# A feature-interaction tower: X0 kept by field, five loaded blocks a unit, one store a unit

### Which function is being tuned?

```python
e = stack([tbl_f[ids[:, f]] for f in range(24)], axis=1)        # X0: (512, 24, 16)
X1 = einsum('bfd,bhd,fho->bod', X0, X0, W0.reshape(24, 24, 64))   # (512, 64, 16)
X2 = einsum('bfd,bhd,fho->bod', X0, X1, W1.reshape(24, 64, 64))
X3 = einsum('bfd,bhd,fho->bod', X0, X2, W2.reshape(24, 64, 64))
z = concatenate([X1.sum(2), X2.sum(2), X3.sum(2)], axis=1)       # (512, 192)
h = concatenate([z, dense_ctx], axis=1)                         # (512, 208)
h = maximum(h @ W_top1 + b_top1, 0)                             # 512 wide
h = maximum(h @ W_top2 + b_top2, 0)                             # 256 wide
y = h @ W_top3                                                  # (512, 1)
```

### Which lines change?

X0 lies in DRAM as one row for each of the 24 fields instead of 16 rows of three fields interleaved. `rx` holds two blocks instead of three, since the product of the first two blocks of `ax` uses the same one; two of `ax` span all partitions and the third is loaded in two halves. A unit is stored by one transfer; all loads are issued on SyncE's queue, as seven transfers and one for `x0i`, which now comes in the order that the transpose wants, so that ScalarE's sort of it goes. The order of work on TensorE and ScalarE within a unit is changed, and the stores are issued at other points. The host's packing of the ids and of W0, W1, W2 and of the selection matrix follows the new order of fields and is left out below.

```diff
-SWITCH = 7
+SWITCH = 6
 WARM = 10
 FIRST_STORES = 3
-START_STORES = {0: 3, 1: 4, 6: 9, 7: 10, 8: 11}
-MID_STORES = {4: 7, 5: 8, 8: 12, 9: 13, 10: 14, 11: 15, 12: 16, 13: 17}
-END_STORES = {2: 5, 3: 6}
-PIECES = [1] + [2] * 3 + [4] * 3 + [2] * 11
+EARLY_STORES = {3: 5, 4: 6, 5: 7, 6: 9, 7: 10, 8: 11, 9: 12}
+LATE_STORES = {0: 3, 1: 4, 5: 8, 9: 13, 10: 14, 11: 15, 12: 16, 13: 17}
 UB = max(SIZES)
 NS = UB // 2 * D
 NU = 2 * NS
-U, V, I, J = 8, 16, 3, 4
+U, W, G, I, J = 8, 8, 2, 3, 4
+V = G * W
...
-AXB, RXB, XCB = 4, 3, 6
+AXB, RXB, X0B = 4, 4, 4
...
         def rows_of(u):
-            m = SIZES[u] * I * D
-            return x0_rows[u][0:V * m].rearrange("(v m) -> v m", m=m)
-
-        def store(eng, u, parts=(0, 1)):
+
+            m = SIZES[u] * D
+            return x0_rows[u][0:F * m].rearrange("(f m) -> f m", m=m)
+
+        def store(eng, u):
 
             n = SIZES[u]
-            eng.wait_ge(gathered[u], 16 * I * n // 16)
+            nb = n // BO
+            eng.wait_ge(gathered[u], 16 * I * nb)
             first = STARTS[u] * F // 128
-            src = emb[:, first:first + I * n // 16].rearrange("p (h i) d -> p h (i d)", i=I)
-            dst = rows_of(u).rearrange("(c h a) (b n) -> c (a b) h n", c=2, h=n // 16, b=n)
-            if 0 in parts:
-                eng.dma_start(dst[0], src).then_inc(stored[u], 16)
-            if 1 in parts:
-                eng.dma_start(dst[1][:, :, 0:2 * D], src[:, :, D:3 * D]).then_inc(stored_again[u], 16)
-                eng.dma_start(dst[1][:, :, 2 * D:3 * D], src[:, :, 0:D]).then_inc(stored_again[u], 16)
+            src = emb[:, first:first + I * nb].rearrange("p (i b) d -> p i (b d)", i=I)
+            dst = x0_rows[u][0:F * n * D].rearrange("(i p x) -> p i x", i=I, x=nb * D)
+            eng.dma_start(dst, src).then_inc(stored[u], 16)
+
+        def load_by_v(eng, u):
+
+            m = SIZES[u] * D
+            rows = rows_of(u)
+            for at, first, k in ((slice(0, 64), 0, 0), (slice(64, 128), W, 0), (slice(0, 128), 2 * W, 1)):
+                src = rows[first:first + W].rearrange("(a w) n -> a w n", a=1)
+                eng.dma_start(rx[at, u % RXB, k * m:(k + 1) * m],
+                              src.to_broadcast([(at.stop - at.start) // W, W, m])).then_inc(rx_in[u % RXB], 16)
+
+        def load_by_u(eng, u):
+
+            m = SIZES[u] * D
+            rows = rows_of(u)
+            for i, at, first in ((0, slice(0, 128), 0), (1, slice(0, 128), U),
+                                 (2, slice(0, 64), 2 * U), (2, slice(64, 128), 0)):
+                k = (at.stop - at.start) // W
+                src = rows[first:first + k].rearrange("u (a n) -> u a n", a=1)
+                eng.dma_start(ax[at, u % AXB, i * m:(i + 1) * m], src.to_broadcast([k, W, m]))\
+                    .then_inc(ax_in[u % AXB], 16)
 
         @block.sync
         def _(sp):
             def load(u):
-
-                m = SIZES[u] * I * D
-                rows = rows_of(u)
-                piece = m // PIECES[u]
-                parts = [slice(k * piece, (k + 1) * piece) for k in range(PIECES[u])]
-
-                def by_v():
-                    sp.wait_ge(stored[u], 16)
-                    sp.wait_ge(stored_again[u], 32)
-                    if u >= RXB:
-                        sp.wait_ge(z1_done, u - RXB + 1)
-                    for at in parts:
-                        src = rows[:, at].rearrange("v (a n) -> v a n", a=1).to_broadcast([V, U, piece])
-                        sp.dma_start(rx[:, u % RXB, at], src).then_inc(rx_in[u % RXB], 16)
-
-                def by_u():
-                    sp.wait_ge(stored[u], 16)
-                    if u >= AXB:
-                        sp.wait_ge(z2_done, products(u - AXB, I - 1))
-                    for at in parts:
-                        src = rows[0:U, at].rearrange("(a u) n -> a u n", a=1).to_broadcast([V, U, piece])
-                        sp.dma_start(ax[:, u % AXB, at], src).then_inc(ax_in[u % AXB], 16)
-
-                if u == 0:
-                    by_u()
-                    by_v()
-                else:
-                    by_v()
-                    by_u()
-                if u >= XCB:
-                    sp.wait_ge(x0_sorted, u - XCB + 1)
-                q = SIZES[u] // GB
-                sp.dma_start(x0c[0:q * U, u % XCB].rearrange("p b i d -> p (b i d)"),
-                             rows[0:U].rearrange("u (q n) -> q u n", q=q)).then_inc(x0c_in[u % XCB], 16)
+                sp.wait_ge(stored[u], 16)
+                if u >= RXB:
+                    sp.wait_ge(z1_done, u - RXB + 1)
+                load_by_v(sp, u)
+                if u >= AXB:
+                    sp.wait_ge(z2_done, products(u - AXB, I - 1))
+                load_by_u(sp, u)
+                if u >= X0B:
+                    sp.wait_ge(x0_turned, u - X0B + 1)
+                k = F * SIZES[u] // GB
+                sp.dma_start(x0i[0:k, u % X0B], rows_of(u).rearrange("f (q n) -> (f q) n", n=GB * D))\
+                    .then_inc(x0i_in[u % X0B], 16)
...
-            store(sp, 0, parts=(1,))
...
             def layer1(u):
-                n = SIZES[u]
-                m = n * I * D
-                dve.wait_ge(rx_in[u % RXB], landed(u, RXB))
-                dve.wait_ge(ax_in[u % AXB], landed(u, AXB))
+                m = SIZES[u] * D
+                dve.wait_ge(rx_in[u % RXB], landed(u, RXB, BY_V))
+                dve.wait_ge(ax_in[u % AXB], landed(u, AXB, BY_U))
                 if u >= 2:
                     dve.wait_ge(l1_done, u - 1)
-                nc.vector.tensor_tensor(z1[:, u % 2, :, 0:n * D].rearrange("p i (b d) -> p i b d", d=D),
-                                        ax[:, u % AXB, 0:m].rearrange("p (b i d) -> p i b d", i=I, d=D),
-                                        rx[:, u % RXB, 0:m].rearrange("p (b i d) -> p i b d", i=I, d=D),
-                                        ALU.mult).then_inc(z1_done, 1)
+                left = ax[:, u % AXB, 0:I * m].rearrange("p (i x) -> p i x", i=I)
+                right = rx[:, u % RXB, 0:2 * m].rearrange("p (k x) -> p k x", k=2)
+                nc.vector.tensor_tensor(z1[:, u % 2, 0:2, 0:m], left[:, 0:2], right[:, 0:1].to_broadcast([128, 2, m]),
+                                        ALU.mult)
+                nc.vector.tensor_tensor(z1[:, u % 2, 2, 0:m], left[:, 2], right[:, 1], ALU.mult).then_inc(z1_done, 1)
 
...
-                left = ax[:, u % AXB, 0:n * I * D].rearrange("p (b i d) -> p i b d", i=I, d=D)[:, i]
-                left = left.rearrange("p (a b) d -> p a b d", a=1).to_broadcast([128, J, n, D])
+                left = ax[:, u % AXB, i * n * D:(i + 1) * n * D].rearrange("p (a s x) -> p a s x", a=1, s=2)
+                left = left.to_broadcast([128, J, 2, n // 2 * D])
...
             def x0_by_column(u):
-                pe.wait_ge(x0_sorted, u + 1)
+                k = F * SIZES[u] // GB
+                pe.wait_ge(x0i_in[u % X0B], landed(u, X0B, 1))
                 if u >= 1:
                     pe.wait_ge(bd_done, u)
-                if u >= 2:
-                    pe.wait_ge(g_copied, u - 1)
-                mm = nc.tensor.transpose(ps7[:, 4 * GC:4 * GC + I * 32], x0i[:].rearrange("p b d -> p (b d)"),
-                                         eye_sb[0:I * 32, 0:I * 32])
-                mm.then_inc(x0_turned, 1)
+                nc.tensor.transpose(ps7[:, 4 * GC:4 * GC + k], x0i[0:k, u % X0B], eye_sb[0:k, 0:k])\
+                    .then_inc(x0_turned, 1)
 
...
-            def outer_sums(u, built):
+            def outer_sums(u):
                 groups = SIZES[u] // 16
-                pe.wait_ge(bd_done, built)
+                pe.wait_ge(bd_done, min(u + 2, UNITS))
...
             for u in range(UNITS):
                 if u >= 1:
                     main2(u - 1, 2)
+                if u >= 2:
+                    outer_sums(u - 2)
+                x0_by_column(u)
                 if SWITCH < u < LAST:
                     main1(u + 1)
                 main2(u, 0)
-                if u >= 2:
-                    outer_sums(u - 2, u)
-                if u == LAST:
+                if u >= 1:
                     x2_by_column(u - 1)
-                    x0_by_column(u)
                 main2(u, 1)
                 if u <= SWITCH:
                     main1(u + 1)
                 if u < LAST:
-                    if u >= 1:
-                        x2_by_column(u - 1)
-                    x0_by_column(u)
                     replicate(u + 1)
-            outer_sums(LAST - 1, UNITS)
+            outer_sums(LAST - 1)
             main2(LAST, 2)
...
-            def x0_sort(u):
-                q = SIZES[u] // GB
-                act.wait_ge(x0c_in[u % XCB], 16 * (u // XCB + 1))
-                if u == 0:
-                    act.wait_ge(x0i_zeroed, 1)
-                if u >= 1:
-                    act.wait_ge(x0_turned, u)
-                for i in range(I):
-                    cp = copy(x0i[i * 32:i * 32 + q * U], x0c[0:q * U, u % XCB, :, i])
```

(112 more changed lines are left out.)

### What does the profiler show before the change?

The page is one execution under the profiler, slowest core; times in us unless marked ns, Lnnn a source line. Parts: engine busy times, 40 slices in busy tenths (PEclk is TensorE's granted clock), DMA queues, the critical chain, the costliest instruction groups (busy, mean ns, idle before and its releaser), DMA issues.

```text
span 208.1 us, 4516 instructions
## 1 busy us (share of the span) xinstructions
PE 179.2 (86%) x1790; PEld 121.4 (58%) x1790; DVE 146.1 (70%) x107; ACT 79.8 (38%) x277; POOL 101.4 (49%) x100
## 2 busy tenths in 40 slices
PE   0094939966989598999999999999999998899995
PEld 0082838763646374657676676766667675556541
DVE  1004680894979895979999999998999979610213
ACT  3000333463271526263617545364454545620310
POOL 3777777787878787887878777500000000000000
PEclk9999696999999999999999999999999999999999
DMA  4375767658589494968869699599679300000000
GB/s 109 79 171 133 229 166 179 157 146 213 166 224 257 94 256 88 274 141 220 232 134 274 143 245 242 122 251 260 143 196 283 102 3 0 0 3 0 0 0 0
DMA packets 30630, 30.88 MB, mean 148 GB/s; under 512 B 16817, under 2 KB 24113, under 8 KB 30610
## 3 DMA queue, kind: packets, MB, share of 16 engines
q1 hardware_dynamic: 14674, 28.25, 49.5%
q10 hardware_dynamic: 12864, 1.55, 5.5%
q0 software_dynamic: 3072, 0.79, 4.0%
HBM read 29.01 MB, written 1.57 MB: 147 GB/s over the span
## 4 chain that ended last, share of the span: by engine, by line
PE 42%; POOL 24%; DMA 15%; issue 8%; DVE 4%; ACT 3%; SPq 2%; ACTq 2%; DVEq 0%
POOL emb L205 24%; PE x_ps L327 19%; DMA x_rows<-emb 8%; DMA ax<-x_rows 4%; PE ps L361 4%; PE x_ps L303 4%; PE x_ps L431 3%; DVE z L233 3%; PE ring L315 3%; PE x_ps L414 3%; PE ring L368 2%; ACT bd L491 2%; DMA emb<-table,idx_sb 2%; PE ring L425 2%; PE ps L347 1%
## 5 line engine op out<-in xcount | busy, mean ns | idle before, releaser
L233 DVE TENSOR_TENSOR z<-ring,ax 128x2048 f32<-128x2048 f32 (+1 forms) x54 | 108.2, 2046 | 19.6 <-PE ring L315 19.6
L205 POOL DMA_INDIRECT emb<-table,idx_sb x96 | 101.2, 1054 | 31.7 <-issue 29.0
L327 PE MATMUL x_ps<-z,w_sb 128*64 128x256 f32 (+1 forms) x864 | 96.6, 368 | 14.1 <-ACT x_sb L446 10.3
L327 PEld LDWEIGHTS x_ps<-z,w_sb 128*64 128x64 f32 x864 | 60.9, 142 | 40.6 <-ACT x_sb L446 15.3
L219 DVE TENSOR_TENSOR z<-ax,rx 128x1536 f32<-128x1536 f32 (+1 forms) x18 | 28.5, 1582 | 15.8 <-DMA rx<-x_rows 11.8
L491 ACT ACTIVATE bd<-ps,mask_sb 128x96 f32<-128x96 f32 (+1 forms) x144 | 35.4, 438 | 0.3 <-PE ps L338 0.2
L446 ACT ACTIVATE x_sb<-x_ps 128x256 f32<-128x256 f32 (+1 forms) x36 | 13.3, 369 | 54.0 <-PE x_ps L303 36.7
L303 PE MATMUL x_ps<-z,w_sb 128*64 128x256 f32 (+1 forms) x216 | 24.3, 361 | 0.4 <-DVE z L219 0.4
L315 PE MATMUL ring<-x_sb,sel_sb 32*128 32x256 f32 (+1 forms) x288 | 18.9, 377 | 1.7 <-ACT x_sb L446 0.9
L303 PEld LDWEIGHTS x_ps<-z,w_sb 128*64 128x64 f32 x216 | 15.3, 141 | 6.8 <-DVE z L219 1.0
L446 ACT ACTIVATE g_sb<-ps 128x416 f32<-128x416 f32 (+1 forms) x18 | 8.6, 479 | 26.1 <-PE ps L361 24.9
(11 more groups left out here) (31 smaller groups left out, 44.1 us busy)
## 6 DMA issues: line engine op xcount, KB each, us to landing
ax<-x_rows SPq DMA_DIRECT2D x23, 384.0 KB
rx<-x_rows SPq DMA_DIRECT2D x23, 384.0 KB
rx<-x_rows SPq DMA_DIRECT2D x18, 192.0 KB
ax<-x_rows SPq DMA_DIRECT2D x18, 192.0 KB
emb<-table,idx_sb POOLq DMA_INDIRECT x96, 2.5
w_sb<-w SPq DMA_DIRECT2D x2, 384.0 KB, 5.0
x_rows<-emb ACTq DMA_DIRECT2D x14, 48.0 KB, 3.6
x0c<-x_rows SPq DMA_DIRECT2D x14, 48.0 KB
```

The costliest lines, as they stand in the source:

```text
L205: nc.gpsimd.indirect_dma_start(out=emb[:, g, :], out_offset=None, in_=table[:, :], in_offset=bass.IndirectOffsetOnAxis(ap=idx_sb[:, g:g + ...
L233: nc.vector.tensor_tensor(z2[:, u % 2, i, 0:J * n * D].rearrange("p (j s n) -> p j s n", j=J, s=2), right[:, :, :, 0:n // 2 * D], left, AL ...
L327: mm = nc.tensor.matmul(x2_ps[s * H:(s + 1) * H, 0:ns], w1_sb[:, i, j], z2[:, u % 2, i, at], start=(i == 0 and j == 0), stop=(i == I - 1 a ...
```

### How fast was the old version?

| what | before |
|---|---|
| median of three runs | 210.18 us (209.73 to 210.58) |
| the profiled execution's own time | 209.91 us |
| its span in the profile | 208.1 us |
| mean granted clock of TensorE | 0.984 of full speed |
| TensorE busy | 179.2 us (86%) |
| VectorE busy | 146.1 us (70%) |
| ScalarE busy | 79.8 us (38%) |
| GpSimd busy (the gathers) | 101.4 us (49%) |
| moved by DMA | 30.88 MB in 30630 packets |

### What did the forecast say?

VectorE was taken to starve at unit boundaries until about 92 us, then TensorE and VectorE alike to need about 9 us a unit. The terms -3.5 - 1.5 - 0.7 + 1 + 0.5 - 0.5 = -4.7 gave 205.5 us (201.5 to 209.2).

### Did it help?

The kernel now needs 1.3% more time.

The changed kernel took 215.23 us (median of four runs, 212.47 to 217.13), against 210.38 us for the kernel before (209.73 to 211.40, four runs). The ratio is 1.0128, 95% interval 1.0069 to 1.0187: slower by 1.3%, clear of noise though under 2%. Its profiled execution took 213.72 us, with a span of 211.9 us.

What follows compares the result with a forecast made beforehand.

Steps and rivals of the forecast that it cites:

- Moving unit 4's store behind X2's copy gives 3.5 us: Ahead of unit 2: with X2's copy first, unit 1's products run while ScalarE waits; 3 to 4 us gained, called 3.5.
- Making layer 1's product two units ahead from unit 7 on, one unit earlier, gives 1.5 us if unit 8 has been loaded by then: Unit 6: VectorE's 2.43 us wait for TensorE goes with the earlier switch, if unit 8 is loaded; 1.5 us gained.
- A loaded block fewer helps the queue, by 0.5 us: Load queue: a sixth of the bytes less, together with one store instead of three, gains 0.5 us.
- Eight issues a unit cost 1 us: First three units, small and loaded late: eight transfers where most units had five, 0.61 us an issue; 1 us lost.
- From 92 us on the change removes nothing: After about 92 us a unit takes about 9 us on TensorE and VectorE alike; nothing removed lies there, no gain counted.
- The last unit gains 0.7 us: Last unit: the transpose is issued ahead of the products, against TensorE's 0.71 us stand during the block build; 0.7 us gained.
- A second layer-1 instruction costs 0.03 us: VectorE: two layer-1 instructions a unit instead of one, some 0.03 us each over 18 units; 0.5 us lost, an estimate.
- The strongest way to slower that the prediction named: Units 1 to 6: short-piece stores and eight issues delay loads 1 to 2 us each, some 7.5 us; 212 us; slower 0.13.

### Why was the prediction wrong?

The forecast was 205.5 us (201.5 to 209.2) and faster; it came out slower, at 1.0128 of before. The main cause is one that the sum did not hold: **four of the seven loads of a unit went through 8 of the 16 DMA engines.** Each writes 64 partitions from 8 source rows repeated 8 times, so its source has 8 entries outermost. With these four read from 16 rows outermost instead, and transfers, bytes, packet size and the order of work unchanged, layer 1's waits for loads fell from 12.0 to 3.6 us and the kernel took 206.6 us instead of 213.1 us. The load queue's packets rose by 576, which is 8 for each of 72 transfers. Point by point:

- *Moving unit 4's store behind X2's copy gives 3.5 us.* Right in mechanism, undersized: the wait ahead of unit 2 fell from 5.19 to 0.96 us, and unit 2 began 5.1 us sooner. Unit 1's loads also landed in time.
- *Making layer 1's product two units ahead from unit 7 on, one unit earlier, gives 1.5 us if unit 8 has been loaded by then.* The condition failed. The extra layer-1 product of unit 6 waited 4.25 us for its load and the one ahead of it 2.59 us, where the kernel before waited 1.13 us. TensorE stood idle for 2.11 us behind the first of these waits, and its granted clock then was 0.77 in 74.2 to 79.5 us and 0.58 in 79.5 to 84.8 us: at its lower level of 1.2 GHz for about half of the one and most of the other. Over 60 to 100 us it was 0.91, where it had been 1.00. With the four loads on 16 engines it was 1.00 again, but unit 8's load was still waited for, for 2.4 us: from unit 6 to unit 8 that kernel took 21.8 us, the changed one 26.1 and the one before 22.6, so the switch and the loads together gained 0.8 us of the 1.5.
- *A loaded block fewer helps the queue, by 0.5 us.* **This is the step that failed.** It counted bytes over all engines. The mean fell by a sixth, but the engines that finish last went from 96 to 112 KB a unit of `rx` and `ax`. In place of 0.5 us gained the runs show 6.5 us lost to the split. The busy share of the DMA engines in the profile (0.73 in 60 to 100 us) hides it, being a mean over loaded and idle engines. The same division, put into the kernel before by cutting its `rx` loads at partition 64, made that one 250.1 us instead of 211.0.
- *Eight issues a unit cost 1 us.* Roughly right, and small: the first layer-1 product began 0.8 us later (16.67 against 15.83 us), and the first layer-2 product behind it 0.3 us (19.80 against 19.47 us).
- *From 92 us on the change removes nothing*, so the sum had no term for that stretch. This is the second cause. There TensorE has no slack, and the change moved both transposes in between 64-column products. A unit took 9.32 us instead of 8.87. With the loads on 16 engines, putting the transposes back together in ten units gave 4.4 us more (206.6 to 202.2 us); with the loads as they were it gave nothing (214.5 and 215.6 us against 212.5 and 213.7), because layer 1 then waited for loads instead (15.6 us). The prediction read the move only for whom it unblocks, not for what it costs the engine that limits. The Trainium skill has a rule that bears on it ("TensorEngine Tiling (Array Packing)", section "Key Properties"): "Changing tiling mode (not just tile) drains the TensorE". The trace agrees in so far as each group behind a 128-column one took about 0.15 us more; that this is a drain was not tried apart.
- *The last unit gains 0.7 us.* About right: from the last unit's first product to the end took 34.9 us instead of 35.9.
- *A second layer-1 instruction costs 0.03 us.* It is nearer 0.07 us: the pair of a large unit took 1.73 us from start to next start (51.80 to 53.53) where one took 1.66 us (53.86 to 55.52). It lies on no path where TensorE limits.

The strongest way to slower that the prediction named, loads landing late in units 1 to 6 through short stores and more issues, has the right symptom with the wrong reason: with eight issues and the same packet sizes the waits are 3.6 us, about the 3.4 us of before, once all engines share the loads. And of the 12.0 us of waits only 2.1 us lie in units 1 to 6. That its 212 us is near the result is luck. With both causes removed the kernel took 202.8 us, 0.959 of before, which is 8.7 us less where the sum had 4.7. So the rest of the change gained 4 us more than the sum said, and the two costs that the sum left out took it all back. The edited loads held other values, so 202.8 us says what the traffic costs, not that such a kernel is finished: a real one needs 16 entries outermost in the source of each transfer. For the third block of `ax` a second copy of the first rows behind the last ones in DRAM would give them; neither that nor a way for `rx` was tried.

### What carries over to other kernels?

Work out for each transfer how many DMA engines serve it, from the outermost sizes of both sides, and compare the bytes of the most loaded engine, not their sum; loads outstanding for microseconds at a mean busy share of the engines of about a half were the sign here. A queue's packet count, at unchanged bytes and packet size, tells the number of engines, one closing packet each. And on an engine without slack, the order of work is itself a cost: keep products of one tile shape together before asking whom an earlier instruction would unblock.

### What did the runs show of the hardware?

- Loads of 64 partitions whose source has 8 entries outermost (8 rows each repeated 8 times, or 8 repeats of 8 rows) were served by 8 DMA engines; from 16 rows repeated 4 times the same loads used 16. The packet counts show the number: 576 more with 16, 320 fewer when 40 transfers were cut to 8, and the totals of 16786 and 14674 come out exactly. That all of these loads go to the same eight is inferred from the time; no run shows the engines one by one.
- An estimate, if the same eight serve all these loads: counting `rx` and `ax` alone, the loaded engines moved about 12 KB/us each, pauses included, in the two kernels that had the imbalance (144 KB in 12.1 us; 112 KB in 9.8 us, from layer 1 at 91.00 to 120.31 us over three units), against some 16 KB/us each in an unbroken stretch of the kernel before (about 260 GB/s over sixteen).
- A group of 64-column products behind one of 128 columns took TensorE about 0.15 us more (1.88 against 1.73 us for 16 products, 1.45 against 1.29 us for 12). That happened three times a unit in the changed kernel's order and once in that of before; X0's transpose, alone between 64-column products, took 0.15 us more as well. All of it is booked as longer products, not as idle time: TensorE was busy for 182.6 us with the loads alone put right and for 177.9 us with the transposes together as well.
- Behind 2.54 us of idle TensorE the granted clock was 0.75 and then 0.50 for some 4 us, and 12 products took 2.72 us; behind 1.18 us at the same place in the run with the loads on 16 engines it stayed at 1.00, and they took 1.52 us.
